# Window attention with group norm on one core: channel statistics shared by one product, tiles and order remade

### Which function is being tuned?

```python
def _gn(v, G=32, eps=1e-05):                 # groups of 4 channels
    g = v.reshape(B_, G, C_ // G, H_, W_)
    return ((g - mean(g)) / sqrt(var(g) + eps)).reshape(v.shape)

def _L0_conv_ref(x, Wqkv, bqkv, Wproj, bproj):
    g = window_attn(xr, Wqkv, bqkv, scale) @ Wproj + bproj
    l = window_attn(pool2x2(x), Wqkv, bqkv, scale)
    l = resize_bilinear(blur_rows(l) + blur_columns(l), (B, C, H, W))
    return g + l

x = x + _L0_conv_ref(_gn(x), ...)
```

### Which lines change?

It makes four changes.

1. **Statistics.** The 12 numbers that `bn_stats` leaves for a channel (two halves, each with two triples of count, mean and squared deviation) are written into four places by a product with a 0/1 pattern (`in_group`), so that only the place of the channel within its group is not zero. One product with a 0/1 group matrix gives each channel all 16 triples of its group, and a constant product into the same bank (`eps_apart`) adds epsilon to the squared deviations. One `bn_aggr` over 48 numbers then gives mean and variance plus epsilon. The second trip through PE, the squares and the copies are gone. POOL makes the offset by one instruction for each batch.
2. **Biases.** They are loaded as four rows of 128 numbers by two transfers that ACT issues, turned by PE into the bank of the scores, and copied out by ACT. All users of a bias wait for that copy.
3. **Idle products.** `WARM` now has (4), (2, 2) and (1): 9 blocks of 128 columns.
4. **Tiles and order.** The first pooled tile moves from place 3 to place 2 (counted from 0), the second stays at 6, and all four lists in `ORDER` are rewritten: V0 goes ahead of the second pair product, the results of batch 0 come before those of batch 1, POOL's four `add` stand after its last `H`, and the stores go 0, 2, 1.

```diff
-TILES = [(0, 0), (0, 1), (1, 0), (None, 0), (1, 1), (2, 0), (None, 1), (2, 1), (3, 0), (3, 1)]
+TILES = [(0, 0), (0, 1), (None, 0), (1, 0), (1, 1), (2, 0), (None, 1), (2, 1), (3, 0), (3, 1)]
...
-        ("mean", 0), ("var", 0), ("mean", 1), ("var", 1), ("xt", 0, 0), ("xt", 0, 1), ("Q", 0), ("zero",), ("K", 0),
...
+        ("gs", 0), ("bias",), ("gs", 1), ("xt", 0, 0), ("zero",), ("xt", 0, 1), ("Q", 0), ("K", 0), ("V", 0),
+        ("lt", 0), ("Q", 1), ("gs", 2), ("xt", 1, 0), ("K", 1), ("Q", 2), ("xt", 1, 1), ("K", 2), ("Q", 3),
...
-STORES = [0, 1, 2]
+STORES = [0, 2, 1]
...
-WARM = {("mean", 0): (4, 2), ("var", 0): (1,), ("mean", 1): (2, 2)}
+WARM = {("gs", 0): (4,), ("gs", 1): (2, 2), ("xt", 0, 0): (1,)}
...
-            for a in range(3):
-                sp.dma_start(bias_qkv[:, a:a + 1],
-                             b_qkv[a * C:(a + 1) * C].rearrange("(p a) -> p a", a=1)).then_inc(bias_loaded, 16)
-            sp.dma_start(bias_p[:, :], b_proj.rearrange("(p a) -> p a", a=1)).then_inc(bp_loaded, 16)
...
             def inverse_std(g):
-                bs = slice(STATS[g][0], STATS[g][-1] + 1)
-                pool.wait_ge(gvar_done, g + 1)
-                nc.gpsimd.tensor_tensor(rstd[:, bs], gvar[:, bs], half_pow[:, 0:len(STATS[g])],
-                                        ALU.pow).then_inc(rstd_done, 1)
+                bs, nb = slice(STATS[g][0], STATS[g][-1] + 1), len(STATS[g])
+                pool.wait_ge(gstat_done, sum(len(b) for b in STATS[:g + 1]))
+                nc.gpsimd.tensor_tensor(rstd[:, bs], gstat[:, bs, 1], half_pow[:, 0:nb], ALU.pow).then_inc(rstd_done, 1)
             def offsets(g):
                 bs = slice(STATS[g][0], STATS[g][-1] + 1)
                 pool.wait_ge(rstd_done, g + 1)
-                pool.wait_ge(stat_read, 2 * g + 2)
-                nc.gpsimd.tensor_tensor(offset[:, bs], neg_mean[:, bs], rstd[:, bs], ALU.mult).then_inc(offset_done, 1)
+                for b in STATS[g]:
+                    ins = nc.gpsimd.tensor_scalar(offset[:, b:b + 1], gstat[:, b, 0:1], rstd[:, b:b + 1], -1.0, ALU.mult,
+                                                  ALU.mult)
+                ins.then_inc(offset_done, 1)
                 nc.gpsimd.tensor_scalar(rstd_low[:, bs], rstd[:, bs], 0.25, None, ALU.mult).then_inc(low_scaled, 1)
...
+            act.dma_start(bias_rows[0:3, :], b_qkv.rearrange("(a p) -> a p", a=3)).then_inc(bias_loaded, 16)
+            act.dma_start(bias_rows[3:4, :], b_proj.rearrange("(a p) -> a p", a=1)).then_inc(bias_loaded, 16)
...
+            act.wait_ge(bias_turned, 1)
+            nc.scalar.copy(bias[:, :], s_ps[:, 0:WIN]).then_inc(bias_made, 1)
...
+            nc.vector.memset(eps_apart[:, :, :, :, 0:2], 0.0).then_inc(apart_set, 1)
+            nc.vector.memset(eps_apart[:, :, :, :, 2], EPS * COUNT / GROUP).then_inc(apart_set, 1)
+            dve.wait_ge(ident_made, 1)
+            nc.vector.tensor_reduce(in_group[:, :], ident[:, :].rearrange("p (g c) -> p c g", c=GROUP), AX.X,
+                                    ALU.add).then_inc(apart_set, 1)
             def batch_stats(b, half):
                 dve.wait_ge(x_loaded[b], 16)
-                nc.vector.bn_stats(bn[:, b, half, :], x_sb[:, b, half * 512:(half + 1) * 512]).then_inc(bn_done, 1)
+                nc.vector.bn_stats(bn[:, b, half * 6:(half + 1) * 6],
+                                   x_sb[:, b, half * 512:(half + 1) * 512]).then_inc(bn_done, 1)
                 if half == 1:
                     dve.wait_ge(bn_done, max(nth("DVE", ("bn", b, h)) for h in range(2)))
-                    nc.vector.bn_aggr(mv[:, b, :], bn[:, b, :, :].rearrange("p h s -> p (h s)")).then_inc(mv_done, 1)
-            def spread(g):
-                bs, nb = slice(STATS[g][0], STATS[g][-1] + 1), len(STATS[g])
-                dve.wait_ge(mean_summed, g + 1)
-                m = stat_ps[:, 0:2 * nb].rearrange("p (b s) -> p b s", s=2)
-                nc.vector.tensor_tensor(dev[:, bs], mv[:, bs, 0], m[:, :, 0], ALU.subtract).then_inc(dev_done, 1)
-                nc.vector.tensor_scalar(neg_mean[:, bs], m[:, :, 0], -1.0, None, ALU.mult).then_inc(stat_read, 1)
-                nc.vector.tensor_copy(gstat[:, bs, :].rearrange("p b s -> p (b s)"),
-                                      stat_ps[:, 0:2 * nb]).then_inc(stat_read, 1)
-                dve.wait_ge(dev_done, g + 1)
-                nc.vector.tensor_tensor(dev2[:, bs], dev[:, bs], dev[:, bs], ALU.mult).then_inc(dev2_done, 1)
-            def variance(g):
-                bs, nb = slice(STATS[g][0], STATS[g][-1] + 1), len(STATS[g])
-                dve.wait_ge(var_summed, g + 1)
-                dve.wait_ge(stat_read, 2 * g + 2)
-                nc.vector.scalar_tensor_tensor(out=gvar[:, bs], in0=stat_ps[:, 0:nb], scalar=EPS, in1=gstat[:, bs, 1],
-                                               op0=ALU.add, op1=ALU.add).then_inc(gvar_done, 1)
+                    dve.wait_ge(apart_set, 3)
+                    nc.vector.tensor_tensor(bn_apart[:, b, :, :], bn[:, b, :].unsqueeze(1).broadcast_to([P, GROUP, 12]),
+                                            in_group[:, :].unsqueeze(2).broadcast_to([P, GROUP, 12]),
+                                            ALU.mult).then_inc(bn_spread, 1)
+            def group_stats(g):
+                dve.wait_ge(bn_shared, g + 1)
+                for i, b in enumerate(STATS[g]):
+                    nc.vector.bn_aggr(gstat[:, b, :], stat_ps[:, i * 48:(i + 1) * 48]).then_inc(gstat_done, 1)
...
-            def group_means(g):
-                bs, nb = slice(STATS[g][0], STATS[g][-1] + 1), len(STATS[g])
-                pe.wait_ge(mv_done, max([j for j in among("DVE", "bn") if j[2] == 1].index(("bn", b, 1)) + 1
-                                        for b in STATS[g]))
+            def share_stats(g):
+                bs = slice(STATS[g][0], STATS[g][-1] + 1)
+                to = stat_ps[:, 0:48 * len(STATS[g])]
                 if g >= 1:
-                    pe.wait_ge(gvar_done, g)
-                nc.tensor.matmul(stat_ps[:, 0:2 * nb], group_mean[:, :], mv[:, bs, :].rearrange("p b s -> p (b s)"),
-                                 start=True, stop=True).then_inc(mean_summed, 1)
-            def group_variances(g):
-                bs, nb = slice(STATS[g][0], STATS[g][-1] + 1), len(STATS[g])
-                pe.wait_ge(dev2_done, g + 1)
-                pe.wait_ge(stat_read, 2 * g + 2)
-                nc.tensor.matmul(stat_ps[:, 0:nb], group_mean[:, :], dev2[:, bs], start=True,
-                                 stop=True).then_inc(var_summed, 1)
+                    pe.wait_ge(gstat_done, sum(len(bs) for bs in STATS[:g]))
+                else:
+                    pe.wait_ge(group_made, 1)
+                    pe.wait_ge(apart_set, 3)
+                nc.tensor.matmul(to, group_sum[:, :], eps_apart[:, bs].rearrange("p b c h s -> p (b c h s)"), start=True,
+                                 stop=False)
+                pe.wait_ge(bn_spread, max([j for j in among("DVE", "bn") if j[2] == 1].index(("bn", b, 1)) + 1
+                                          for b in STATS[g]))
+                nc.tensor.matmul(to, group_sum[:, :], bn_apart[:, bs, :, :].rearrange("p b c s -> p (b c s)"), start=False,
+                                 stop=True).then_inc(bn_shared, 1)
+            def turn_bias():
+                pe.wait_ge(bias_loaded, 32)
+                nc.tensor.matmul(s_ps[:, 0:WIN], bias_rows[:, :], ident[0:WIN, 0:WIN], is_transpose=True, start=True,
+                                 stop=True).then_inc(bias_turned, 1)
```

More of the change, by code:

```diff
@@ L137 @@
-WARM = {("mean", 0): (4, 2), ("var", 0): (1,), ("mean", 1): (2, 2)}
-STORES = [0, 1, 2]
+        ("pool", 0, 0), ("pool", 1, 0), ("std", 0), ("keyb",), ("off", 0), ("pool", 0, 1), ("pool", 1, 1),
+        ("std", 1), ("off", 1), ("pool", 2, 0), ("pool", 2, 1), ("pool", 3, 0), ("diff", 2), ("std", 2), ("off", 2),
+        ("diff", 3), ("pool", 3, 1), ("diff", 4), ("den", 0), ("div", 0), ("diff", 5), ("diff", 6), ("den", 1),
[3 rows of a table added]
+        ("H", 8, 0), ("H", 8, 1), ("add", 0, 0), ("add", 0, 1), ("add", 1, 1), ("add", 1, 0),
+    ],
+}
@@ L532, in value_0_put @@
                     v0 = v0.broadcast_to([P, 2, NW])
-                nc.scalar.activation(to, v0, ACT.Identity, bias=bias_qkv[:, 2:3]).then_inc(v0_put, 1)
+                nc.scalar.activation(to, v0, ACT.Identity, bias=bias[:, 2:3]).then_inc(v0_put, 1)
             def exponent(m):
@@ L692, in result @@
                     to, low, add = column_part(to, s), column_part(low, s), column_part(add, s)
-                nc.vector.scalar_tensor_tensor(out=to, in0=low, scalar=bias_p[:, 0:1], in1=add, op0=ALU.add,
+                nc.vector.scalar_tensor_tensor(out=to, in0=low, scalar=bias[:, 3:4], in1=add, op0=ALU.add,
                                                op1=ALU.add).then_inc(res_dve, 1)
             for kind, *at in ORDER["DVE"]:
```

(2 more changed lines are left out.)

94 lines of the change are left out of this document (43 added, 51 removed), and 41 rows, old and new, of the table ORDER.

### Where does the old version spend its time?

One profiled execution on the slowest core, in us unless ns is written; L12 is line 12 of the kernel. 1 busy time (PEld: TensorE's weight loads), 2 busy tenths in 40 slices (PEclk: granted clock), 3 DMA queues, 4 the chain that ended last, 5 costly groups with the idle time before them and its releaser, 6 DMA issues.

```text
span 71.5 us, 1471 instructions
## 1 busy us (share of the span) xinstructions
PE 64.3 (90%) x496; PEld 47.3 (66%) x496; DVE 55.7 (78%) x88; ACT 41.1 (57%) x81; POOL 54.0 (75%) x79
## 2 busy tenths in 40 slices
PE   0997879999999999999999999899999999999900
PEld 0435753665556857757956857599689989998700
DVE  0059899979949998986999999999969985542560
ACT  5200049886688949773874783945839789252200
POOL 5979859855864719999999699999996999980000
PEclk9999999999999999999999999999999999999998
DMA  0998980000000000000000000000000000049565
GB/s 0 307 368 294 332 306 7 0 0 0 9 5 0 0 0 0 0 5 9 0 0 0 5 0 0 0 9 0 0 0 0 0 0 0 0 170 369 216 238 190
DMA packets 2311, 5.07 MB, mean 71 GB/s; under 512 B 768, under 2 KB 1024, under 8 KB 2304
## 3 DMA queue, kind: packets, MB, share of 16 engines
q1 hardware_dynamic: 2160, 4.72, 18.1%
q10 hardware_dynamic: 144, 0.26, 1.0%
HBM read 2.89 MB, written 2.10 MB: 70 GB/s over the span
## 4 chain that ended last, share of the span: by engine, by line
PE 79%; DMA 9%; DVE 2%; issue 2%; SPq 2%; ACT 1%; DVEq 1%; ACTq 0%
PE q_ps L774 12%; PE s_ps L813 10%; PE k_ps L765 9%; DMA x_sb<-in_x 9%; PE v_ps L791 8%; PE ot_ps L827 7%; PE job_ps L850 7%; PE job_ps L867 6%; PE job_ps L742 4%; PE v_ps L788 3%; PE k_ps L850 2%; PE k_ps L867 2%; PE job_ps L754 2%; PE s_ps L850 1%; PE s_ps L867 1%
## 5 line engine op out<-in xcount | busy, mean ns | idle before, releaser
L436 POOL TENSOR_TENSOR pv<-pv 128x512 f32<-128x512 f32 x18 | 22.9, 1275 | 1.0 <-DVE pv L676 0.6
L621 DVE TENSOR_TENSOR qk<-q_sb,k_ps 128x1536 f32<-128x1536 f32 x10 | 17.3, 1734 | 0.7 <-PE k_ps L765 0.4
L676 DVE TENSOR_TENSOR pv<-prob_w,v_ps 128x1536 f32<-128x1536 f32 x9 | 15.6, 1736 | 0.2 <-PE v_ps L791 0.2
L544 ACT COPY ot<-ot_ps 128x512 f32<-128x512 f32 x9 | 5.3, 586 | 7.3 <-PE ot_ps L827 7.3
L578 DVE BATCH_NORM_STATS2 bn<-x_sb 128x6 f32<-128x512 f32 x8 | 5.3, 675 | 4.6 <-DMA x_sb<-in_x 4.6
L765 PE MATMUL k_ps<-xd,w_sb 128*128 128x384 f32 x20 | 8.4, 501 | 0.0
L774 PE MATMUL q_ps<-xt,w_sb 128*128 128x512 f32 x16 | 8.3, 597 | 0.1
L791 PE MATMUL v_ps<-w_sb,xd 128*128 128x128 f32 x60 | 8.3, 275 | 0.0
L507 ACT ACTIVATE q_sb<-q_ps,bias_qkv 128x512 f32<-128x512 f32 x10 | 6.8, 682 | 2.0 <-PE q_ps L774 2.0
L813 PE MATMUL s_ps<-qk,head_sum 128*32 128x192 f32 x160 | 7.5, 329 | 0.0
L791 PEld LDWEIGHTS v_ps<-w_sb,xd 128*128 128x128 f32 x60 | 7.5, 192 | 0.0
(11 more groups left out here) (102 smaller groups left out, 121.0 us busy)
## 6 DMA issues: line engine op xcount, KB each, us to landing
x_sb<-in_x SPq DMA_DIRECT2D x4, 512.0 KB, 5.2
out<-out_sb SPq DMA_DIRECT2D x3, 512.0 KB, 3.3
resize_sb<-in_resize SPq DMA_DIRECT2D x1, 512.0 KB, 5.7
out<-out_sb SPq DMA_DIRECT2D x1, 256.0 KB, 2.0
out<-out_sb ACTq DMA_DIRECT2D x1, 256.0 KB, 2.1
w_sb<-in_L_conv_Wqkv SPq DMA_DIRECT2D x1, 192.0 KB, 4.4
wp_sb<-in_L_conv_Wproj SPq DMA_DIRECT2D x1, 64.0 KB, 5.6
bias_qkv<-in_L_conv_bqkv SPq DMA_DIRECT2D x3, 0.5 KB, 6.0
```

What stands on the lines that cost most here:

```text
L436: nc.gpsimd.tensor_tensor(first, first, other, ALU.add).then_inc(summed[i], 1)
L621: nc.vector.tensor_tensor(qk[:, m % 2, :, :, n % 2, :], q, k, ALU.mult).then_inc(qk_done, 1)
L676: nc.vector.tensor_tensor(to, p, v, ALU.mult).then_inc(pv_done, 1)
```

### What were the times without the change?

| what | us |
|---|---|
| three runs | 75.31, 72.94, 75.45 (median 75.31) |
| the profiled execution | 73.2 |
| its span, first to last instruction | 71.5 |
| granted TensorE clock, mean | 0.995 |
| PE busy | 64.3 (90%) |
| DVE / POOL / ACT busy | 55.7 / 54.0 / 41.1 |

### What was predicted before the run?

PE was taken to bound the kernel, unbroken from 9.82 to 67.95 us. An earlier start saves 1.4, the stretch's 0.2 cancels the tail's: span 71.5 to 70.1, execution 73.2 to 71.8 us; own range 71.0 to 72.6, full 70.5 to 74.7.

### What happened to the run time?

Faster: a run takes 2.9% less time than it did.

The changed kernel takes 71.73 us (median of 4 executions, 70.77 to 73.73), the kernel before 74.23 beside it (4, 72.94 to 75.45). The ratio is **0.9706**, 95% interval 0.9683 to 0.9728, taken from the executions of both that were not disturbed. The profiled execution took 71.01 us, with a span of 69.3, so it is 2.2 us shorter than the profiled one of before (73.2, span 71.5). The forecast was 71.8. A second comparison on another occasion, with six executions of the same file, gave a ratio of 0.9809 (0.972 to 0.9897), which leaves open whether the gain is above 2%.

The account below looks back on a forecast made before the run.

Parts of the forecast that it names:

- Step 1: Batch 0's statistics on DVE: the spreading product over 48 numbers replaces the per-channel merge, takes 0.2 us, ends at 5.87.
- Steps 2 and 3: Batch 0's statistics: PE's 48-column product takes 0.45 us, DVE's merge over 48 numbers 0.3; statistics ready at 6.9, not 8.14.
- Step 5: DVE's scalings run at once, 0.54 us each, so PE's first turning of x begins at 8.4 instead of 9.82.
- Step 6: DVE stops for batch 3's x until 9.75; K0 starts at 11.05 instead of 12.52, 1.5 us sooner.
- Steps 7 and 8: From K0 to the second scores: S0 at 18.5, set by PE; maximum at 20.0; S1 at 22.7, PE keeps 1.4 us.
- the first rival: DVE takes the gain back through costlier spreading and merging, mostly before M1: 72.8 to 73.5 us, no change; chance 0.20.
- The second stretch: PE's unbroken work from the first turning of x to its end: keeps its length, gives 0.2 us at best.
- The stop before `low`: PE's single wait over 0.2 us in its unbroken work, 0.27 us, which the new order can remove.
- the slips: Tight hand-overs to PE along the new list (O needing POOL's H, P needing earlier O), set at +0.1 us.
- The tail: Residual additions and stores after PE's end: POOL's additions end near 65.1, stores crowd together, costing 0 to 0.8, taken 0.2.
- the richer start: Rival: early M1, no PE slips, stores not held by POOL's adds; 1.5 + 0.3 + 0.4 give 71.0 us; chance 0.17.
- The clock rival: With fewer idle products TensorE stays at its lower 1.2 GHz level into the real work: 74.7 us, slower; chance 0.13.

Follow-up runs that it names:

- the repeated run: The changed kernel run once more without any edit, beside the kernel before: ratio 0.9809 (0.972 to 0.9897), profiled execution 71.09 us.
- the second experiment: Old two-trip statistics, old bias columns and 11 idle blocks in the new order of tiles, steps and stores: ratio 0.9868 to the kernel before, profiled 71.99 us.

### Why was the prediction right, and where it was not?

The result was 71.73 as a median and 71.01 profiled, against 71.8 predicted from the profiled execution. That the median meets the forecast is luck: it lies between executions of 71.01 and 72.45, and the forecast was made for one like the profiled one, whose 71.01 is at the lower edge of the forecast's own range. As a ratio 1.9% was forecast; 2.9% was measured, and 1.9% in the second comparison. Between the profiled executions the sum was short by 0.8 us: 2.2 gained where it had 1.4. By its steps:

- **Step 1 failed.** Spreading, taken at 0.2, measured 1.07. Even the upper end that I named, 0.56 from the subtraction over 384 numbers, was too low, because I scaled by elements. It was POOL's reading of x that made it long. By its own last sign (wrong if DVE's small steps cost 0.5 or more) the prediction's mechanism fails at this step, though its time holds. The cause could be seen in the trace of before. The squaring of one number took 0.56, and it ended with POOL's pooling rows (6.19 + 1.04 = 7.23; 6.68 + 0.56 = 7.24), while the next one took 0.15. I did not look what ran beside it. Timeline of the kernel before:

```profile
6.19 1.04 POOL L416 TENSOR_TENSOR rows<-x_sb 128x512 f32<-128x512 f32 x1
...
9.16 0.15 DVE L592 TENSOR_TENSOR dev<-dev 128x1 f32<-128x1 f32 x1
```

- Steps 2 and 3: product 0.42 (I took 0.45), merge 0.36 (0.3).
- **Step 5**: turning at 8.86, not 8.4. **Step 6**: no stop at 9.75, since batch 3 was there at 9.38. In the repeated run the port was free and the stop was there, to 9.88. So the two misses hide each other, and my K0 of 11.05 stands against 11.16 and 11.18. That S1 came out at 22.71 for 22.7 is owed partly to this.
- Steps 7 and 8: S0 18.48 (18.5), M0 14.04 (14.0), the maximum at 19.99 (20.0) with 0.43 of wait left. DVE had the room that I gave it; the first rival didn't happen.
- **The second stretch** was the mis-sized term: 0.75 gained, where the prediction gave it 0.2 at best and set the tail's 0.2 against that. The stop before `low` was priced by its bracket, 0.27. With the restart behind it, it cost 0.50. The gap at V5 (0.20) I had not seen, and the slips that I set against it came to under 0.1: every profile in the new order has 43.03 to 43.09 there, whatever its start.
- **The tail**: 0 instead of +0.2 (3.51 behind PE, 3.55 before). POOL's four additions ended at 64.24, not 65.1, and the stores hid.
- The biases cost nothing, as said, but I didn't see what they give: as columns they cost the changed kernel 1.3 us.

Of the rivals, the richer start had its size nearly right (71.0) and its place wrong: 1.4 came ahead of S1 (about 0.5 of it from the order, as the second experiment has it), 0.75 from the order behind it, and nothing from the end. The clock rival didn't happen in the profiled execution, yet it is no fancy: 1.6 us when the idle products go. The other four long executions that were profiled (74.12, 72.18, 75.57, 75.5) all show long passes as well: the first two up to about 10 us, the last two from there to 16.

What stays open:

- Why batch 3 lands 6.4 to 8.1 us after its issue from one profile to the next (6.4 and 7.2 for the changed kernel itself).
- What makes the long executions. Of 43 executions of the kernel before with a recorded clock, 18 took over 74 us; 17 of these had a mean granted clock of 0.954 to 0.977, while all shorter ones had 0.989 or more. The changed kernel's 73.73 had 0.976. So the lower level goes with them, but why it came is not known. For the changed kernel's executions of 72.0 to 72.5 beside 71.09 the clock is given as 0.99 to 1.00, which, as below, proves little, and none of them was profiled.
- What the tile places alone do, since they were not parted from the lists.
- What the new statistics give at the start of the old order, where the only profile has the lower clock, and by themselves in the new order, where the idle products changed with them.

### What carries over to other kernels?

Where PE works without a break, an order was worth its gaps and nothing else here: look for pieces of the chain that are longer than their equals, and price a stop with its restart. At a start where several late things hide one another (a port, a transfer, a bias, the clock), one edit shows little, and an edit can do harm when its counterpart is missing: the new order with early biases and the old statistics came out at 1.0166. When one instruction has two durations, read what the neighbour engine did before reading its shape.
